# Folding the score rows on GpSimd before the all-zero test of a graph-attention kernel, with a new order of work

**Trace summary.** The page is one execution under the profiler, slowest core; times in us unless marked ns, Lnnn a source line. Parts: engine busy times, 40 slices in busy tenths (PEclk is TensorE's granted clock), DMA queues, the critical chain, the costliest instruction groups (busy, mean ns, idle before and its releaser), DMA issues.

```text
span 198.6 us, 5165 instructions; the slowest of 8 cores (197.0 to 198.6 us)
## 1 busy us (share of the span) xinstructions
PE 184.0 (93%) x1784; PEld 143.9 (72%) x1784; DVE 146.3 (74%) x509; ACT 120.1 (60%) x362; POOL 108.1 (54%) x156
## 2 busy tenths in 40 slices
...
DMA packets 6936, 13.17 MB, mean 66 GB/s; under 512 B 896, under 2 KB 5120, under 8 KB 6912
## 3 DMA queue, kind: packets, MB, share of 16 engines
...
## 4 chain that ended last, share of the span: by engine, by line
PE 87%; DVE 5%; ACT 3%; issue 2%; POOL 1%; POOLq 0%; DVEq 0%; ACTq 0%
PE psum L430 65%; PE psum L497 5%; PE psum L549 5%; PE psum L578 4%; PE psum L563 3%; PE psum L538 3%; PE psum L438 2%; ACT probs L666 2%; DVE scores_or_probsT L832 1%; DVE w_full_lo L704 1%; ACT qkT L598 1%; DVE x1T_lo L713 1%; DVE x L873 1%; ACT scores_or_probsT L598 0%; POOLq L201 0%
## 5 line engine op out<-in xcount | busy, mean ns | idle before, releaser
L430 PE MATMUL psum<-actT_hi,w_sides_hi 128*128 128x256 f16 x144 | 39.3, 273 | 0.0
L430 PE MATMUL psum<-actT_lo,w_sides_hi 128*128 128x256 f16 x144 | 39.3, 273 | 0.0
L430 PE MATMUL psum<-actT_hi,w_sides_lo 128*128 128x256 f16 x144 | 39.2, 273 | 0.0
L666 ACT ACTIVATE probs<-scores_or_probsT,minus_max 128x128 f32<-128x128 f32 x96 | 37.0, 391 | 0.2 <-DVE minus_max L832 0.2
L980 POOL TENSOR_TENSOR probs<-probs,prob_scale 128x512 f32<-128x512 f32 x24 | 24.6, 1044 | 21.1 <-DVE prob_scale L864 21.0
L832 DVE CUSTOM_DVE_ANT_0 scores_or_probsT<-psum,edge_bias 128x128 f32<-128x128 f32 x96 | 21.6, 285 | 4.7 <-PE psum L538 4.7
L713 DVE TENSOR_TENSOR sidesT_lo<-psum,sidesT_hi 128x512 f16<-128x512 f32 x24 | 16.3, 684 | 9.3 <-ACT sidesT_hi L598 9.2
L430 PE MATMUL psum<-x1T_hi,w_sides_hi 128*128 128x256 f16 x72 | 20.4, 283 | 1.7 <-DVE x1T_lo L713 1.5
L598 ACT ACTIVATE sidesT_hi<-psum 128x512 f16<-128x512 f32 x24 | 14.3, 596 | 11.3 <-PE psum L430 11.3
L430 PE MATMUL psum<-x1T_hi,w_sides_lo 128*128 128x256 f16 x72 | 20.5, 284 | 0.0
L430 PE MATMUL psum<-x1T_lo,w_sides_hi 128*128 128x256 f16 x72 | 20.4, 283 | 0.0
...
## 6 DMA issues: line engine op xcount, KB each, us to landing
...
```

The source lines that it names most:

```text
L430: last = pe.matmul(to, lhs(lh, t), rhs(rh, t), start=(t == 0 and k == 0), stop=(t == HC - 1 and k == 2))
L666: last = act.activation(probs[s][:, h, :], scores_or_probsT[s][:, h, :], ACT.Exp, bias=minus_max[s][:, h:h + 1], scale=-1.0, accum_out=row ...
```

**Old kernel.**

- time, 3 runs: 200.89 us (200.38 to 201.0)
- the profiled execution: time, span of its slowest core: 200.48 us, 198.6 us
- TensorE busy: 184.0 us, 93% of the span
- VectorE busy: 146.3 us, 74%
- ScalarE busy: 120.1 us, 60%
- GpSimd busy: 108.1 us, 54%
- share of TensorE in the chain that ended last: 87%
- TensorE idle in the first 20 us, in the last 8.6 us: 3.5 us, 5.4 us
- longest waits of TensorE after its start: 1.8, 1.6 and 1.5 us

**Reference program.**

```python
for l in range(2):                                  # first part
    u = u_left * adj_upper + u_right * adj_lower.T  # both from h @ W @ h.T / sqrt(384)
    att = exp(u) * adj / (sum(exp(u) * adj, axis=2) + 1e-10)
    h = relu(layer_norm(att @ (h @ W_lin.T + b_lin), ln_a, ln_b))
x = layernorm(x + h)
a = einsum('bnhd,bmhd->bhnm', q, k) * 384 ** -0.5 + adj[:, None]      # second part
pad_mask = all(a == 0, axis=-1)                     # a row of scores that is all zero
a = nan_to_num(softmax(where(pad_mask[..., None], -inf, a)))          # gives a row of zeros
out = layernorm(x + einsum('bhnm,bmhd->bnhd', a, v) @ Wo.T + bo)
```

**Change tried.**

`min` no longer reads the 128x1536 scores as soon as they are written. Once the exponentials of a third have been taken, GpSimd adds the right half of each score row (64 columns) to the left half, in place, and then the second quarter to the first; `min` waits for all three thirds and reduces the 12x32 columns that are left. The timetable is a new one, with three `fold` entries for each graph, and all other entries in other places; its entries are otherwise the same. Two waits of VectorE on older graphs' statistics are added.

```diff
@@ TIMETABLE @@
-0:load_w0 1:load_xT 0:load_xT 0:load_w1 0:load_w2 0:w_hi0 1:x_hi 1:x_lo 0:x_hi 0:w_hi1 0:w_lo0 0:load_w3 0:x_lo 0:w_lo1
...
-6:scores0 4:p_copy1 5:live 4:p_copy2 6:probs0 7:direct 5:inverse 6:scores1 6:scores2 5:prob_scale 4:oT 6:residual
-6:probs1 7:scores0 6:min 7:scores1 6:probs2 6:v 7:v 5:p_scale0 6:live 6:inverse 5:p_scale1 5:p_scale2 6:prob_scale
-7:probs0 4:o_hi 7:probs1 7:scores2 7:probs2 4:o_lo 6:p_scale0 5:v 7:min 5:pT0 7:live 5:pT1 5:p_copy0 5:p_copy1 7:inverse
...
+0:load_xT 0:x_hi 0:load_w0 1:load_xT 0:w_hi0 0:x_lo 0:load_w1 1:x_hi 0:load_w2 0:w_hi1 0:w_hi2 0:w_lo0 1:x_lo 0:m0_0
...
+6:scores2 7:direct 5:p_scale1 6:fold0 5:pT0 6:fold1 7:v_bias 6:probs2 5:p_scale2 7:scores0 4:oT 7:scores1 4:o_hi 4:o_lo
+7:scores2 5:pT1 7:probs0 7:probs1 6:fold2 5:p_copy0 7:probs2 6:inverse 6:min 6:live 6:v 5:pT2 6:prob_scale 4:y 4:add
+7:fold0 6:p_scale0 5:p_copy1 6:pT0 7:fold1 7:fold2 5:p_copy2 4:bn_out 7:inverse 6:p_copy0 5:oT 7:min 7:live 6:p_scale1
...
@@ -314,6 +315,7 @@
         gain_ready = Signal(sem("gain_ready"), {"gain": ["scaled", "shifted"]})
         x1_ready = Signal(sem("x1_ready"), simple("x1"))
         residual_ready = Signal(sem("residual_ready"), simple("residual"))
+        folded = Signal(sem("folded"), {f"fold{k}": [f"half{k}", f"fold{k}"] for k in range(THIRDS)})
         min_ready = Signal(sem("min_ready"), simple("min"))
         probs_ready = Signal(sem("probs_ready"), simple(*(f"probs{k}" for k in range(THIRDS))))
         result_ready = Signal(sem("result_ready"), simple("result"))
@@ -750,6 +752,9 @@
 
                 s = n % SETS
 
+                if l == 0 and n >= SETS:
+
+                    dve.wait_ge(aggr_ready.sem, aggr_ready.at(n - SETS, "sum"))
                 dve.wait_ge(filled.sem, filled.at(n, f"ctx{l}"))
                 dve.bn_stats(bn[FIRST][s][:, :], bank(n, f"ctx{l}", 0, H)).then_inc(own.sem, 1)
                 dve.tensor_scalar(eps_term[s][:, :], bank(n, f"ctx{l}", H, H + 1), 1e-3, W_SCALE * 1e-3 * 1e-10,
@@ -758,6 +763,9 @@
             def aggregate(n, k, name):
 
                 dve.wait_ge(own.sem, own.at(n, f"bn_{name}"))
+                if name == "ctx0" and n >= SETS:
+
+                    dve.wait_ge(x1_ready.sem, x1_ready.at(n - SETS, "x1"))
                 dve.bn_aggr(moments[k][n % SETS][:, :], bn[k][n % SETS][:, :]).then_inc(aggr_ready.sem, 1)
 
             def add_eps(n, k, name):
@@ -838,8 +846,8 @@
             def minima(n):
                 s = n % SETS
 
-                dve.wait_ge(dve_took.sem, dve_took.at(n, f"third{THIRDS - 1}"))
-                dve.tensor_reduce(minus_min[s][:, :], scores_or_probsT[s][:, :, :], AX, ALU.max)\
+                dve.wait_ge(folded.sem, folded.latest(*((n, f"fold{k}") for k in range(THIRDS))))
+                dve.tensor_reduce(minus_min[s][:, :], scores_or_probsT[s][:, :, 0:P // 4], AX, ALU.max)\
                    .then_inc(min_ready.sem, 1)
 
             def live_rows(n):
@@ -942,6 +950,19 @@
                 pool.tensor_tensor(lo, input_or_hT[s][:, :, :], hi, ALU.subtract)\
                     .then_inc(h_ready.sem, 1)
 
+            def fold(n, k):
+
+
+                scores = scores_or_probsT[n % SETS][:, third_heads(k), :]
+
+                pool.wait_ge(probs_ready.sem, probs_ready.at(n, f"probs{k}"))
+                pool.tensor_tensor(scores[:, :, 0:P // 2], scores[:, :, 0:P // 2], scores[:, :, P // 2:P], ALU.add)\
+                    .then_inc(folded.sem, 1)
+
+                pool.wait_ge(folded.sem, folded.at(n, f"half{k}"))
+                pool.tensor_tensor(scores[:, :, 0:P // 4], scores[:, :, 0:P // 4], scores[:, :, P // 4:P // 2], ALU.add)\
+                    .then_inc(folded.sem, 1)
+
             def deviation(n, name):
 
                 pool.wait_ge(aggr_ready.sem, aggr_ready.at(n, name))
@@ -997,6 +1018,7 @@
 
             pool.wait_ge(consts_ready, 1)
             run({"masks": masks, "x_lo": x_lo, "h_lo": h_lo, "gain": gain, "residual": residual,
+                 **{f"fold{k}": lambda n, k=k: fold(n, k) for k in range(THIRDS)},
                  **{f"{name}{l}": lambda n, step=step, l=l: step(n, l) for l in range(2) for name, step in
                     (("side", side), ("att", att))},
                  **{f"p_scale{k}": lambda n, k=k: p_scale(n, k) for k in range(THIRDS)},
```

More of the change, by code:

```diff
@@ L95 @@
-6:probs1 7:scores0 6:min 7:scores1 6:probs2 6:v 7:v 5:p_scale0 6:live 6:inverse 5:p_scale1 5:p_scale2 6:prob_scale
-7:probs0 4:o_hi 7:probs1 7:scores2 7:probs2 4:o_lo 6:p_scale0 5:v 7:min 5:pT0 7:live 5:pT1 5:p_copy0 5:p_copy1 7:inverse
-7:prob_scale 5:v_bias 7:v_bias 4:y 6:p_scale1 6:pT0 6:p_scale2 5:pT2 7:p_scale0 5:p_copy2 6:v_bias 4:add 7:p_scale1
-6:p_copy0 6:pT1 6:p_copy1 6:pT2 4:bn_out 6:p_copy2 5:oT 7:pT0 7:pT1 4:aggr_out 5:o_hi 7:p_copy0 6:oT 7:p_copy1 6:o_hi
-7:p_scale2 7:pT2 4:var_out 5:o_lo 7:p_copy2 6:o_lo 4:root_out 5:y 7:oT 4:result 5:add 5:bn_out 7:o_hi 6:y 5:aggr_out
@@ L100 @@
-7:o_lo 7:y 5:var_out 6:add 5:root_out 6:bn_out 5:result 6:aggr_out 7:add 6:var_out 5:store 4:store 6:root_out 7:bn_out
-7:aggr_out 7:var_out 7:root_out 6:result 7:result 6:store 7:store
+0:load_xT 0:x_hi 0:load_w0 1:load_xT 0:w_hi0 0:x_lo 0:load_w1 1:x_hi 0:load_w2 0:w_hi1 0:w_hi2 0:w_lo0 1:x_lo 0:m0_0
+0:load_w3 0:w_lo1 0:w_hi3 0:w_lo2 0:m_hi0_0 0:load_lin0_rows 0:m0_1 0:w_lo3 0:load_adj 3:load_xT 0:m0_2 3:x_hi
+1:load_adj 0:m_lo0_0 0:masks 0:load_w4 1:lin0 0:m_hi0_1 0:m_lo0_1 0:m_hi0_2 3:x_lo 0:m_lo0_2 1:edge_bias 2:load_xT 1:u0
@@ new lines @@
+2:load_adj 2:x_hi 1:masks 1:mask0 1:lin_bias0 0:u0 3:load_adj 1:side0 0:lin0 0:mask0 0:load_w6 0:lin_bias0 2:x_lo 1:exp0
+0:load_w9 0:side0 0:load_w7 0:exp0 2:m0_0 1:att0 1:ctx0 1:bn_ctx0 0:att0 0:ctx0 1:aggr_ctx0 0:w_hi4 2:m_hi0_0 0:bn_ctx0
+1:root_ctx0 0:aggr_ctx0 1:spread0 2:edge_bias 0:w_hi6 0:load_rows 1:scale0 0:root_ctx0 1:shift_ctx0 0:spread0 0:scale0
+0:w_hi7 0:load_w5 0:load_w10 2:m0_1 2:m0_2 0:shift_ctx0 0:load_w12 1:norm0 1:zT 0:norm0 1:load_x 2:m_hi0_1 2:m_hi0_2
+0:w_lo6 3:lin0 1:relu 0:w_lo4 1:h_hi 2:m_lo0_0 2:m_lo0_1 1:h_lo 0:zT 2:m_lo0_2 0:w_lo7 0:relu 2:u0 0:h_hi 3:u0 0:w_hi5
@@ new lines @@
+2:lin0 3:lin_bias0 0:h_lo 2:masks 0:w_lo5 2:mask0 3:masks 0:m1_0 0:m_hi1_0 5:load_xT 0:m1_1 2:side0 0:edge_bias 3:mask0
+0:m_lo1_0 4:load_xT 3:side0 2:exp0 0:m_hi1_1 0:m_lo1_1 3:exp0 0:m1_2 0:m_hi1_2 0:load_w11 3:att0 0:m_lo1_2 2:att0 3:ctx0
+3:load_x 0:lin1 0:u1 4:x_hi 0:w_hi10 3:bn_ctx0 1:u1 3:aggr_ctx0 3:root_ctx0 0:w_hi12 3:edge_bias 0:mask1 2:lin_bias0
+4:x_lo 1:lin1 2:ctx0 0:lin_bias1 3:spread0 0:load_w8 3:scale0 1:mask1 0:side1 1:side1 3:shift_ctx0 0:exp1 1:lin_bias1
+3:norm0 0:att1 4:lin0 3:zT 5:x_hi 0:ctx1 1:exp1 1:att1 5:x_lo 1:ctx1 2:bn_ctx0 2:aggr_ctx0 0:bn_ctx1 0:aggr_ctx1
@@ new lines @@
+2:root_ctx0 4:m0_0 0:root_ctx1 1:bn_ctx1 3:relu 4:load_adj 1:aggr_ctx1 2:spread0 5:lin0 2:scale0 0:spread1 1:root_ctx1
+2:shift_ctx0 4:masks 0:w_hi8 1:spread1 0:w_lo10 2:norm0 3:h_hi 2:zT 0:scale1 2:relu 1:scale1 5:load_adj 4:lin_bias0
+3:h_lo 4:m_hi0_0 2:h_hi 4:m0_1 5:lin_bias0 0:shift_ctx1 2:h_lo 4:m0_2 2:m1_0 2:m1_1 4:m_lo0_0 2:m1_2 5:masks
+1:shift_ctx1 1:norm1 1:gain 4:m_hi0_1 1:sum 2:m_hi1_0 1:bn_sum 0:norm1 4:m_lo0_1 4:m_hi0_2 6:load_xT 1:aggr_sum 0:w_hi9
+4:m_lo0_2 2:m_lo1_0 2:m_hi1_1 2:m_hi1_2 2:m_lo1_1 2:load_x 2:m_lo1_2 1:var_sum 0:w_lo12 5:u0 3:u1 2:u1 3:mask1 0:load_x
@@ new lines @@
+2:lin1 7:load_xT 0:gain 3:side1 2:mask1 5:mask0 5:side0 1:root_sum 0:sum 3:lin1 0:w_hi11 3:exp1 2:lin_bias1 1:x1 5:exp0
+5:att0 2:side1 0:w_lo9 3:att1 4:u0 2:exp1 0:bn_sum 2:att1 1:xT 3:lin_bias1 6:x_hi 0:aggr_sum 0:w_lo8 1:xT_hi 0:var_sum
+5:ctx0 6:x_lo 5:bn_ctx0 0:root_sum 2:ctx1 7:x_hi 7:load_adj 0:x1 3:ctx1 3:bn_ctx1 6:load_adj 6:lin0 5:aggr_ctx0 1:xT_lo
+7:x_lo 3:aggr_ctx1 0:xT 2:bn_ctx1 2:aggr_ctx1 3:root_ctx1 2:root_ctx1 3:spread1 4:mask0 0:xT_hi 2:spread1 4:side0
+0:xT_lo 6:masks 3:scale1 2:scale1 2:shift_ctx1 4:exp0 4:att0 2:norm1 6:m0_0 6:lin_bias0 6:m0_1 0:w_lo11 5:root_ctx0
@@ new lines @@
+6:m_hi0_0 3:shift_ctx1 6:m_hi0_1 3:norm1 5:spread0 4:ctx0 2:gain 6:m_lo0_0 0:qk0 6:m0_2 6:m_lo0_1 4:bn_ctx0 5:load_x
+5:scale0 0:qk_hi0 5:shift_ctx0 6:m_hi0_2 0:qk_lo0 2:sum 4:aggr_ctx0 1:residual 5:norm0 2:bn_sum 2:aggr_sum 4:root_ctx0
+4:spread0 6:m_lo0_2 0:qk1 4:scale0 4:shift_ctx0 0:qk_hi1 3:gain 0:qk2 5:zT 6:u0 3:sum 3:bn_sum 7:masks 3:aggr_sum
+4:norm0 0:qk_lo1 0:qk_hi2 3:var_sum 0:qk_lo2 4:zT 0:residual 6:mask0 2:var_sum 3:root_sum 3:x1 7:u0 1:direct 2:root_sum
+5:relu 4:relu 7:mask0 3:xT 0:v 4:h_hi 2:x1 6:side0 1:scores0 1:scores1 6:exp0 5:h_hi 7:side0 4:h_lo 5:h_lo 7:lin0 6:att0
@@ new lines @@
+3:xT_hi 3:xT_lo 1:scores2 7:lin_bias0 1:probs0 0:v_bias 1:probs1 2:xT 0:direct 0:scores0 2:xT_hi 1:fold0 2:residual
+7:exp0 2:xT_lo 7:att0 6:ctx0 4:m1_0 2:qk0 1:probs2 0:probs0 0:scores1 4:load_x 6:bn_ctx0 0:scores2 0:probs1 0:probs2
+7:ctx0 1:fold2 7:bn_ctx0 1:fold1 1:min 1:inverse 0:fold1 2:qk_hi0 6:aggr_ctx0 7:aggr_ctx0 2:qk1 2:qk_hi1 2:qk_lo0
+7:root_ctx0 1:live 7:spread0 4:m_hi1_0 2:qk2 2:qk_hi2 7:scale0 6:root_ctx0 7:shift_ctx0 7:norm0 6:spread0 1:prob_scale
```

(11 more changed lines are left out.)

17 lines of the change are left out of this document (added).

**Predicted.** The prediction took TensorE to bound the kernel; 1.6 us from its gaps and about 1 us from the clock, against 0.3 us for the longer chain, gave 2.3 us less: 198.6 us, range 195.2 to 202.0.

**Outcome.** The kernel now needs 2.6% more time.

| | before | after |
|---|---|---|
| time | 200.71 us (200.38 to 201.0, 5 runs) | 205.98 us (204.72 to 206.59, 5 runs) |
| ratio, 95% interval | | 1.0263 (1.0244 to 1.0283) |
| the profiled execution: time, span of its slowest core | 200.48 us, 198.6 us | 204.72 us, 202.9 us |
| VectorE busy | 146.3 us | 142.2 us |
| GpSimd busy | 108.1 us | 135.3 us |

What follows compares the result with a forecast made beforehand.

Steps and rivals of the forecast that it cites:

- The path that the prediction chose: TensorE, busy for 184.0 of 198.6 us; time can come only from its gaps and clock, in the last graphs' attention.
- The new order may close about a third of the 4.9 us of TensorE's gaps, 1.6 us less: TensorE's idle time in the last graphs' attention, 3.1 us from 140 to 160 and 1.8 us from 170 to 180 us.
- the predicted sum of 2.3 us less: Whole kernel: 1.6 us from gaps and about 1 us from the clock, against 0.3 us for the longer chain.
- VectorE saves 1.25 us per graph: VectorE's test: 1.74 us per graph goes, a reduction estimated at 0.5 us stays; 10 us less in all.
- GpSimd has 24 to 37 us to do and has the room: GpSimd: six additions per graph, 1.0 to 1.5 us per third; it is busy for 108 us before.
- The longer chain behind the last exponential costs 0.3 us: Fold, reduction and two small operations add about 2 us before probabilities are scaled, mostly hidden; 0.3 us charged.
- The strongest way to the other side: Longer chain with GpSimd's queue idles TensorE between the last four graphs, 1.5 us per pair; clock falls; 202.5 us; slower 0.30.
- With shorter gaps, 1 us of the clock comes back: TensorE's granted clock after its gaps in the last graphs' attention: shorter gaps win back about 1 us.
- the 3.2 us of the prediction: TensorE time lost to a granted clock of 0.85 and 0.83, ten microseconds each, after the gaps: about 3.2 us.

**Why the prediction was wrong.**

I predicted 198.6 us (195.2 to 202.0), faster; it is 205.98 us, a ratio of 1.0263 (1.0244 to 1.0283). The path that the prediction chose (TensorE, its gaps in the attention of the last graphs) was the right place, the sign of what happens there was wrong.

**The main cause is the new order of work, not the folds.** With the new order and no folds at all, the test on the full rows as it was, the kernel took 208.75 us, 3.9% over the kernel before. With the folds out and the late test kept on 32 columns of each row (the other 96 left out of the test), and the scale of graph 7 moved ahead, it took 205.16 us, still 2.0% over; the kernel after, on the same chip, took 206.47 us. With the new order, no folds and the full test, putting only the last 148 of the 829 entries (from about graph 4's score products on) back into their old order cut the stretch from the first exponential of graph 4 to the end from 43.3 to 40.6 us; before it was 38.0 us, after it is 43.4 us. Where the order loses is seen in TensorE's timeline, at the four score products of graphs 4 to 7 (start us, us, engine, line, operation, and in brackets the idle time before them and what ended it). The kernel after:

```profile
157.39 0.68 PE L540 MATMUL psum<-qkT 32*128 32x128 f16 x36 [1.65 <-DVE qkT L715]
...
162.10 0.68 PE L540 MATMUL psum<-qkT 32*128 32x128 f16 x36 [1.76 <-DVE minus_max L840]
...
170.67 0.68 PE L540 MATMUL psum<-qkT 32*128 32x128 f16 x36 [1.45 <-DVE v L733]
...
175.39 0.68 PE L540 MATMUL psum<-qkT 32*128 32x128 f16 x36 [1.39 <-DVE minus_max L840]
```

All four wait, 6.25 us in all. Before, on a core whose clock stayed up (core 5), the first and the fourth waited, 3.32 us in all:

```profile
156.95 0.68 PE L538 MATMUL psum<-qkT 32*128 32x128 f16 x36 [1.55 <-DVE x1T_lo L713]
...
161.68 0.68 PE L538 MATMUL psum<-qkT 32*128 32x128 f16 x36
...
168.67 0.68 PE L538 MATMUL psum<-qkT 32*128 32x128 f16 x36
...
171.70 0.68 PE L538 MATMUL psum<-qkT 32*128 32x128 f16 x36 [1.77 <-ACT scores_or_probsT L598]
```

With the new order, no folds and the last 148 entries put back (core 4 of that kernel) it reads:

```profile
159.37 0.68 PE L540 MATMUL psum<-qkT 32*128 32x128 f16 x36
...
164.12 0.68 PE L540 MATMUL psum<-qkT 32*128 32x128 f16 x36
...
170.77 0.68 PE L540 MATMUL psum<-qkT 32*128 32x128 f16 x36 [0.91 <-DVE qkT L715]
174.15 1.15 PE L540 MATMUL psum<-qkT 32*128 32x128 f16 x36 [2.11 <-ACT scores_or_probsT L600]
```

The stretch from the first exponential of graphs 4 to 7 to the last takes 22.2 us before, and 23.9 us with the new order and the short reduction, whether folds are in or out. With the last 148 entries put back it is 22.2 us again on the core that is least disturbed by the granted clock, and 24.4 us in the median, with a clock of 0.76 to 0.83 from 160 to 180 us.

From the last exponential to TensorE's last product it takes 10.3 us before and 12.2 us with the new order and no folds, each on cores with a clock of 1.00 from 180 to 190 us. Of these 1.9 us the later test can explain little: with the scale of graph 7 moved ahead the last scaling ended 4.3 us after the last exponential, against 3.7 us before, and the last product came no earlier than with a last scaling at 6.4 us. With the new order and the full, early test it takes 12.2 us on the lowest core as well, and with the last 148 entries of that kernel put back it takes 10.5 to 11.8 us.

Step by step:

- *The new order may close about a third of the 4.9 us of TensorE's gaps, 1.6 us less.* This step failed, and it is the largest miss. The new order did more of TensorE's work ahead of 160 us (2.4 us less idle time), but then TensorE sat idle for 7.9 us from 160 to 190 us, where it had been idle for 1.8 us (2.6 to 3.1 us on cores whose clock stayed up). In place of 1.6 us less the order cost 3.5 us in the attention of the last four graphs (1.66 us up to the last exponential, 1.86 us behind it); with that the predicted sum of 2.3 us less becomes 2.8 us more. The prediction rested on totals of whole stretches; the order of the entries of graphs 4 to 7 on each engine, which stands in the diff, was no part of it.
- *VectorE saves 1.25 us per graph.* The reduction saved 1.19 us (1742 to 548 ns), as estimated. But `live` went from 163 to 354 ns and the scale from 173 to 346 ns, so 0.83 us is left. The gain is real and was not wasted: with one and the same new order ahead of graph 4, the attention of graph 4 begins at 159.2 us with folds and the short reduction and at 161.1 us without folds and with the full one. It only pays for what that order costs there, since it began at 159.0 us before.
- *GpSimd has 24 to 37 us to do and has the room.* The folds cost 28.5 us. The room was there on average (54% busy), not where the folds fall: GpSimd is busy for 8.61 of 10 us from 170 to 180 us and for 9.55 of 10 from 180 to 190 us. A graph there takes 3.1 us of scalings and 3.6 us of folds in one queue.
- *The longer chain behind the last exponential costs 0.3 us.* The last scaling ended 7.0 us after the last exponential, against 3.7 us. Little of the 3.3 us reached the end: taking the folds out and moving the scale ahead brought it to 4.3 us, and the kernel from 206.47 to 205.16 us. So folds and chain together cost 1.3 us and not 0.3 us. The strongest way to the other side that I named, 202.5 us by the longer chain, GpSimd's queue and the clock, is this term and not the order of work, and it stops 3.5 us short of the measured time.
- *With shorter gaps, 1 us of the clock comes back.* It moved instead. The granted clock stayed at 1.00 from 160 to 180 us (0.85 and 0.83 before on the slowest core) but fell to between 0.67 and 0.85 from 180 to 190 us, on all 8 cores. Without folds and at 1.00 the last product came 12.2 us after the last exponential; with folds it came 13.2 us after it on the lowest core, and 14.6 us on the cores at 0.67 and 0.68. So the clock took 1.0 to 2.4 us there. In the profile of before it was worth less than the 3.2 us of the prediction: cores with a clock of 0.979 over the whole span took 198.6 us and those with 0.994 and 0.995 took 197.0 to 197.2 us, 1.4 to 1.6 us.

The terms, on the lowest cores, before to after: first to last exponential 1.66 us (order), last exponential to last product 1.86 us (order) and 1.0 us (the clock from 180 to 190 us), start to first exponential 0.2 us by the medians. Together 4.8 us, and the lowest spans of the profiled executions differ by 4.7 us (197.0 to 201.7 us). The median spans differ by 5.0 us and the times, which go by the slowest core, by 5.3 us; the rest goes with the clock. That the 1.0 us belongs to the folds is not shown: without folds the cores at a like clock (0.83 to 0.85) took 13.2 us and more too, only fewer cores were at it.

Three things stay open. That the early products (such as `v` of graph 4) are the cover that is missing is argued from the timelines; no run moved one of them alone. What in the new order ahead of graph 4 makes its attention begin 2.1 us late with the full test is not known. And the new order also hands out the PSUM banks anew and came with two added waits of VectorE; no run takes either out alone.
